# Audio tower: output product and layer 3 with activations stationary, shared layer 2 on four tiles, a second bank for projections

## The diff under test

The output product and layer 3 are turned round: the activations are the stationary operand, the weights are streamed, and the result comes out with windows on partitions; `attn_out_T`, `result_T` and both copies are gone. The shared expert's layer 2 has contractions of 64 rows; its four products go to four tiles of 64 x 64 and to two banks, and ScalarE reads both banks in one instruction. The second projections of groups 1 and 2 use bank 7. The split rows `xs` hold each half once instead of twice, and the transposes read it twice. Two one-element activations ahead of ScalarE's sigmoid and softplus are dropped, and some steps of the attention stage move by one place.

```diff
+        def y_bank(g, k):
+            return 7 if k == 1 and g in (1, 2) else 6
 ...
             def x_transpose(g):
+                if g in (2, 3):
+                    pe.wait_ge(y_lo, 2 * g - 2)
 ...
-                        t = nc.tensor.transpose(xt[R * c:R * c + R, i, 0:P], xs[:, 4 * g + i, R * c:R * c + R],
+                        t = nc.tensor.transpose(xt[R * c:R * c + R, i, 0:P], xs[:, 4 * g + i, R * (c % 2):R * (c % 2) + R],
 ...
             def y_project(g, k):
-                if g == 1 and k == 0:
+                if g == 1:
                     pe.wait_ge(packed, 2)
                 else:
-                    pe.wait_ge(y_lo, 2 * g + k - 2)
+                    pe.wait_ge(y_lo, 2 if g == 2 else 2 * g + k - 2)
 ...
             def attn_out(g):
                 pe.wait_ge(z_cp, 4 * g + 4)
-                for half in range(2):
-                    for c in range(2):
-                        for o in range(2):
-                            at = F * c + R * o
-                            z = ZS[:, g % 2, half, :].rearrange("p (b c n) -> p b c n", b=2, c=2)[:, :, c, :]
-                            last = mm(ps[at:at + R, 7, 0:TB].rearrange("p (b n) -> p b n", b=2),
-                                      outW[:, half, R * o:R * o + R], z, start=(half == 0), stop=(half == 1))
+                for t in range(4):
+                    for half in range(2):
+                        for c in range(4):
+                            q0, q1 = R * c, min(R * c + R, P)
+                            last = mm(ps[q0:q1, 7, t * F:(t + 1) * F], ZS[:, g % 2, half, t * P + q0:t * P + q1],
+                                      outW[:, half, :], start=(half == 0), stop=(half == 1))
                 last.then_inc(ao_mm, 1)
-            def attn_out_T(g):
 ...
             def layer2(g, k):
-                n = 3 * g + k
-                if n >= 2:
-                    pe.wait_ge(l2_act, n - 1)
+                if g >= 1 and k == 0:
+                    pe.wait_ge(l2_act, 3 * g)
 ...
                 else:
+                    pe.wait_ge(l2_act, 3 * g + 2)
                     pe.wait_ge(l1_dve, 2 * g + 2)
-                    for c in range(2):
-                        for m in range(2):
-                            at = WF["w2s"][0] + c * 128 + F * m
-                            o = ps[F * m:F * m + F, 3 + n % 2, 0:TG].rearrange("p (b c n) -> p b c n", b=2, c=2)
-                            last = mm(o[:, :, c, :], wf[:, at:at + F],
-                                      H1[:, g % 2, E, 0:TB].rearrange("p (b n) -> p b n", b=2),
-                                      start=True, stop=True)
+                    for m in range(2):
+                        for c in range(2):
+                            at = WF["w2s"][0] + F * m
+                            last = mm(ps[F * m:F * m + F, 3 + c, 0:TB], wf[F * c:F * c + F, at:at + F],
+                                      H1[F * c:F * c + F, g % 2, E, 0:TB], start=True, stop=True)
 ...
             def layer3(g):
-                for c in range(2):
-                    o = ps[F * c:F * c + F, OUT_BANK[g], 0:TB].rearrange("p (b n) -> p b n", b=2)
-                    mm(o, b3s[:, c * F:(c + 1) * F], WT[:, 2 * g:2 * g + 2, :], start=True, stop=False)
-                for k in range(3):
-                    for c in range(2):
-                        o = ps[F * c:F * c + F, OUT_BANK[g], 0:TB].rearrange("p (b n) -> p b n", b=2)
-                        r = H2[:, g % 2, k, :].rearrange("p (b c n) -> p b c n", b=2, c=2)[:, :, c, :]
-                        last = mm(o, wf[:, WF["w3"][0] + k * F:WF["w3"][0] + (k + 1) * F], r,
-                                  start=False, stop=(k == 2))
+                for t in range(4):
+                    b, c = divmod(t, 2)
+                    for q0, q1 in ((0, F), (F, P)):
+                        mm(ps[q0:q1, OUT_BANK[g], t * F:(t + 1) * F], WT[:, 2 * g + b, q0:q1], b3s[:, c * F:(c + 1) * F],
+                           start=True, stop=False)
+                    for k in range(3):
+                        for q0, q1 in ((0, F), (F, P)):
+                            last = mm(ps[q0:q1, OUT_BANK[g], t * F:(t + 1) * F],
+                                      H2[:, g % 2, k, t * P + q0:t * P + q1],
+                                      wf[:, WF["w3"][0] + k * F:WF["w3"][0] + (k + 1) * F],
+                                      start=False, stop=(k == 2))
                 last.then_inc(l3_mm, 1)
-            def result_T(g):
 ...
-            def ao_take(g):
 ...
-                v.tensor_copy(AO[:], ps[:, 7, 0:TB]).then_inc(ao_cp, 1)
 ...
-            def fo_take(g):
 ...
-                v.tensor_copy(FO[:, g % 2, :], ps[:, OUT_BANK[g], 0:TB]).then_inc(fo_cp, 1)
 ...
             def finish(g):
-                dve.wait_ge(to_mm, g + 1)
+                dve.wait_ge(l3_mm, g + 1)
 ...
-            fn(idle[:, 2:3], idle[:, 0:1], ACT.Sigmoid)
-            fn(idle[:, 3:4], idle[:, 0:1], ACT.Softplus)
```

More of the change, by code:

```diff
@@ L56, in columns @@
     return out, at
-CF, NCF = columns([("interp", 128), ("ident", 128), ("dft", 128), ("fold4", 128), ("minus_low", 1)])
+CF, NCF = columns([("interp", 128), ("dft", 128), ("fold4", 128), ("minus_low", 1)])
 CH, NCH = columns([("ident", 128), ("spread", 4 * 128)])
 WA, NWA = columns([("q", H * F), ("k", H * F), ("v", H * F), ("o", H * F)])
-WF, NWF = columns([("w1", E * 128 + F), ("gate", E), ("w2", E * F), ("w2s", 2 * 128), ("w3", 3 * F),
+WF, NWF = columns([("w1", E * 128 + F), ("gate", E), ("w2", E * F), ("w2s", 128), ("w3", 3 * F),
                    ("b1", E + 1), ("b2", 3), ("gb", E), ("b3", 2 * F)])
@@ L136, in build @@
         xn = sb("xn", [P, NB * 2, R])
-        xs = sb("xs", [P, NB * 2, 4 * R], F16)
+        xs = sb("xs", [P, NB * 2, 2 * R], F16)
         half_neg = sb("half_neg", [128, 2 * NB])
         warm = sb("warm", [128, 128], F16)
-        idle = sb("idle", [1, 5])
+        idle = sb("idle", [1, 3])
         wqT = sb("wqT", [128, H // 2, 128])
@@ L202, in build @@
         s_mm, s_act, z_mm, z_cp = (sem(s) for s in ("s_mm", "s_act", "z_mm", "z_cp"))
-        ao_mm, ao_cp, ta_mm, h2_done = (sem(s) for s in ("ao_mm", "ao_cp", "ta_mm", "h2_done"))
+        ao_mm, h2_done = (sem(s) for s in ("ao_mm", "h2_done"))
         mirrored, packed = sem("mirrored"), sem("packed")
@@ L210, in build @@
         l1_mm, l1_act, l1_dve, l2_mm, l2_act = (sem(s) for s in ("l1_mm", "l1_act", "l1_dve", "l2_mm", "l2_act"))
-        wb_mm, mix_done, l3_mm, fo_cp, to_mm, res_done = (
-            sem(s) for s in ("wb_mm", "mix_done", "l3_mm", "fo_cp", "to_mm", "res_done"))
+        wb_mm, mix_done, l3_mm, res_done = (
+            sem(s) for s in ("wb_mm", "mix_done", "l3_mm", "res_done"))
         out_done = [sem("out_done0"), sem("out_done1")]
@@ L353, in y_project @@
                 pe.wait_ge(xt_cp, g + 1)
-                if g == 1 and k == 0:
+                if g == 1:
                     pe.wait_ge(packed, 2)
                 else:
-                    pe.wait_ge(y_lo, 2 * g + k - 2)
+                    pe.wait_ge(y_lo, 2 if g == 2 else 2 * g + k - 2)
                 for i in range(4):
-                    last = mm(ps[R * i:R * i + R, 6, 0:TG], scoreP[:, k, i, :], XT[:, g % 3, :],
+                    last = mm(ps[R * i:R * i + R, y_bank(g, k), 0:TG], scoreP[:, k, i, :], XT[:, g % 3, :],
                               start=True, stop=True)
@@ L490, in _ @@
                     y_project(2, n - 7)
-                if t == (3 if g == 1 else 0) and 1 <= g < NG - 2:
+                if t == (3 if g == 1 else 1) and 1 <= g < NG - 2:
                     x_transpose(g + 2)
-                if t == (4 if g == 1 else 1) and 1 <= g < NG - 2:
+                if t == (4 if g == 1 else 2) and 1 <= g < NG - 2:
                     y_project(g + 2, 0)
-                if t == (5 if g == 1 else 3) and 1 <= g < NG - 2:
+                if t == (5 if g == 1 else 4) and 1 <= g < NG - 2:
                     y_project(g + 2, 1)
-                if t == (4 if g == 1 else 2) and g >= 1:
+                if t == (4 if g == 1 else 3) and g >= 1:
                     if g + 2 < NG:
@@ L504, in _ @@
                     attn_out(g - 1)
-                if t == (7 if g == 1 else 4) and g >= 1:
-                    attn_out_T(g - 1)
                 if t == 7 and g >= 2:
@@ L544, in layer2 @@
                         e = 2 * k + j
-                        last = mm(ps[F * j:F * j + F, 3 + n % 2, 0:TG],
+                        last = mm(ps[F * j:F * j + F, 3 + k, 0:TG],
                                   wf[:, WF["w2"][0] + e * F:WF["w2"][0] + (e + 1) * F], H1[:, g % 2, e, :],
@@ L577, in layer3 @@
                     pe.wait_ge(res_done, g)
-                for c in range(2):
-                    o = ps[F * c:F * c + F, OUT_BANK[g], 0:TB].rearrange("p (b n) -> p b n", b=2)
-                    mm(o, b3s[:, c * F:(c + 1) * F], WT[:, 2 * g:2 * g + 2, :], start=True, stop=False)
-                for k in range(3):
-                    for c in range(2):
```

(60 more changed lines are left out.)

25 lines of the change are left out of this document (1 added, 24 removed).

## What the kernel has to compute

```python
h = tok(x)                                   # (16, 250 windows, 64)
# attention, sigmoid instead of softmax, 8 heads, over a signal's windows
q, k, v = (ln(h) @ W for W in (Wq, Wk, Wv))
attn = sigmoid(einsum('bifh,bjfh->bijh', q, k) * 8.0)
h = h + relu(einsum('bijh,bjfh->bifh', attn, v).reshape(b * s, f * h) @ Wo)
# feed-forward: x = ln(h)
shared = relu(relu(x @ sW1 + sb1) @ sW2 + sb2) @ sW3 + sb3     # 64 -> 64 -> 128 -> 64
expert = relu(relu(x @ eW1 + eb1) @ eW2 + eb2) @ eW3 + eb3     # 4 of 64 -> 128 -> 64 -> 64
out = h + shared + sum over the best 2 experts of weight * expert
```

## The kernel as it stood

| | |
|---|---|
| time, median of 3 runs | 176.49 us (175.88 to 179.6) |
| the profiled execution's own time | 176.44 us |
| its span | 174.6 us |
| busy: TensorE (PE) | 158.1 us, 91% |
| busy: ScalarE (ACT) | 115.1 us, 66% |
| busy: VectorE (DVE) | 116.5 us, 67% |
| share of TensorE in the chain that ended last | 70% |
| stages in the trace | tokens to about 30 us, attention to about 108, feed-forward to 171 |

### Profiler output for the unedited kernel

One profiled execution on the slowest core, in us unless ns is written; L12 is line 12 of the kernel. 1 busy time (PEld: TensorE's weight loads), 2 busy tenths in 40 slices (PEclk: granted clock), 3 DMA queues, 4 the chain that ended last, 5 costly groups with the idle time before them and its releaser, 6 DMA issues.

```text
span 174.6 us, 5624 instructions
## 1 busy us (share of the span) xinstructions
PE 158.1 (91%) x2296; PEld 92.3 (53%) x2296; DVE 116.5 (67%) x293; ACT 115.1 (66%) x158; POOL 52.4 (30%) x94
## 2 busy tenths in 40 slices
PE   7898664699899999999999999999999989999980
PEld 2378322344455566565665574454655746556450
DVE  2397998757988878686854859876388765454520
ACT  2398974769777887979797977457265634555400
POOL 4000029781564872827061523425000000000000
PEclk9999889879999999999999999999999999999998
DMA  4920000065197768586757000000001001011012
GB/s 147 203 101 0 4 0 0 25 180 152 64 235 179 179 194 207 163 211 179 182 162 198 5 4 0 4 0 0 6 0 35 18 11 33 0 29 29 4 32 56
DMA packets 14697, 14.10 MB, mean 81 GB/s; under 512 B 1288, under 2 KB 14444, under 8 KB 14608
## 3 DMA queue, kind: packets, MB, share of 16 engines
q1 hardware_dynamic: 14240, 13.32, 29.0%
q10 hardware_dynamic: 432, 0.43, 0.8%
HBM read 9.14 MB, written 4.60 MB: 79 GB/s over the span
## 4 chain that ended last, share of the span: by engine, by line
PE 70%; DVE 16%; ACT 6%; DMA 3%; issue 2%; DVEq 0%; ACTq 0%
PE ps L416 16%; PE ps L396 13%; PE ps L526 6%; PE ps L545 6%; PE ps L585 5%; PE ps L554 4%; PE ps L428 3%; DMA area<-x_in 3%; PE ps L387 3%; PE ps L594 2%; PE ps L570 2%; PE ps L437 2%; PE ps L359 2%; PE ps L348 1%; PE ps L462 1%
## 5 line engine op out<-in xcount | busy, mean ns | idle before, releaser
L1156 ACT ACTIVATE probs<-ps 125x1000 f32<-125x1000 f32 x64 | 62.0, 1004 | 12.5 <-PE ps L396 9.1
L416 PE MATMUL ps<-probs,xn 124*32 124x250 f32 (+1 forms) x512 | 39.5, 380 | 0.3 <-DVE ZS L806 0.3
L396 PE MATMUL ps<-YS,XT 128*32 128x500 f16 x448 | 34.3, 375 | 0.0
L416 PEld LDWEIGHTS ps<-probs,xn 124*32 124x32 f32 (+1 forms) x512 | 16.3, 110 | 11.7 <-issue 1.1
L1182 ACT ACTIVATE H2r<-ps,wf 128x500 f32<-128x500 f32 x16 | 10.8, 676 | 13.9 <-PE ps L545 13.9
L806 DVE COPY ZS<-ps 128x250 f32<-128x250 f32 x32 | 13.3, 416 | 7.7 <-PE ps L416 7.7
L1014 DVE TENSOR_TENSOR area<-H2r,ps 128x500 f32<-128x500 f32 x16 | 10.8, 674 | 9.5 <-ACT H2r L1182 8.9
L1173 ACT ACTIVATE area<-ps,wf 128x500 f32<-128x500 f32 x24 | 15.9, 672 | 1.5 <-PE ps L526 1.5
L545 PE MATMUL ps<-area,wf 128*64 128x500 f32 x64 | 16.2, 585 | 0.0
L1211 POOL TENSOR_TENSOR norm<-norm,half_neg 125x4 f32<-125x4 f32 (+1 forms) x5 | 6.9, 1396 | 29.3 <-DVE norm L759 29.3
L396 PEld LDWEIGHTS ps<-YS,XT 128*32 128x32 f16 x448 | 11.7, 96 | 7.3 <-ACT probs L1156 2.6
(11 more groups left out here) (159 smaller groups left out, 267.3 us busy)
## 6 DMA issues: line engine op xcount, KB each, us to landing
YS<-y_stage SPq DMA_DIRECT2D x56, 125.0 KB, 3.1
y_stage<-YP SPq DMA_DIRECT2D x14, 250.0 KB, 3.4
tower_out<-res SPq DMA_DIRECT2D x8, 124.0 KB
wf<-wf_in SPq DMA_DIRECT2D x1, 712.0 KB, 9.0
wa<-wa_in SPq DMA_DIRECT2D x1, 512.0 KB, 8.2
area<-x_in SPq DMA_DIRECT2D x1, 210.9 KB
cf<-cf_in ACTq DMA_DIRECT2D x1, 192.5 KB, 2.9
ch<-ch_in ACTq DMA_DIRECT2D x1, 160.0 KB, 3.5
```

The lines of the kernel that those rows point to most:

```text
L396: last = mm(ps[k0:k1, 2 * (n % 2) + j, 0:TG].rearrange("p (h n) -> p h n", h=2), XT[:, g % 3, (2 * bb + cj) * P + k0:(2 * bb + cj) * P + k ...
L416: last = mm(ps[R * hh:R * hh + R, 4 + bb, half * TB:(half + 1) * TB], xn[0:keys, 4 * g + 2 * bb + cj, :], probs[0:keys, n % 3, hh, :], sta ...
L1156: fn(probs[:, n % 3].rearrange("p (j h) n -> p j (h n)", j=2), ps[0:P, 2 * (n % 2):2 * (n % 2) + 2, 0:TG], ACT.Sigmoid, scale=SCORE_SCALE) ...
```

## On the chip

New time over old: 0.960, so faster.

The changed kernel takes 169.18 us (median of 4 runs, 168.07 to 170.33) against 176.34 us for the kernel before; the ratio is 0.960, with a 95% interval of 0.952 to 0.969. The kernel before took 175.88 to 179.6 us in four runs. The prediction was 166.5 us with a range of 163 to 170.5. The profiled execution took 168.07 us, the fastest of the four, with a span of 166.3 us.

A forecast was written before the change was run, and what follows sets the result against it. TensorE was taken to bound the kernel where the change acts. Gains of 3.4 (layer 2), 2.4 (layer 3), 2.8 (output product), 0.9 (end), 1.0 and 0.3 (start) sum to 10.8, less about 0.8: 166.5 us, range 163 to 170.5.

The forecast's parts named there:

- layer 2: Shared expert, feed-forward stage: on four tiles at once it streams half as long, 0.42 us less a group, 3.4 in eight.
- the output product: Attention stage: keeps 0.85 us and loses the transposing 0.44 a group; 3.4 us, cut to 2.8 for ScalarE and VectorE pace.
- layer 3 with the end of the kernel: Feed-forward stage and kernel end: turned layer 3 saves 2.4 us, one copy and one wait fewer at the end 0.9.
- short matmuls load their weights side by side in column tiles: Output product: line 328's 16 short matmuls at 23 ns each, 13 at full clock, were read as streaming alone.
- The rival: Column tiles take turns loading: output product 1.7 us, layer 3 3.0, kernel near 184 us; no separate chance, slower overall 0.04.
- keeps 0.3 of the 0.44 us: Layer 3, per group: weight loads at 60 ns against 53 of streaming cost some 24 x 7 ns of the 0.44 saved.
- The end: End of the kernel: one copy and one wait fewer, 0.9 us by the trace.
- the forecast's layer 3 term: Feed-forward stage: layer 3 keeps its streaming and loses the transposing product, less weight loads; 2.4 us in all.
- all new waits: Whole kernel: a deduction of about 0.8 us from the summed gain of 10.8.
- the second bank: Kernel start: the second projection no longer waits 1.6 us for its bank, worth about 1.0 before ScalarE binds.
- the halved split: Kernel start: the halved split gains 0.3 us.

## Looking back

### Why the prediction held in its total and where it missed

The prediction forecast 166.5 us, 10 us less; the kernel takes 169.18, 7.2 us less (ratio 0.960). The time lies in the range and the direction is right. The main cause of the gain is layer 3 turned round: with it put back alone the kernel took 171.48 us (ratio to before 0.974), and its feed-forward stage 64.98 us in place of 61.19. So it accounts for 3.8 of the 8.4 us between the two traces. The total came within the range because the terms missed in both directions: layer 2 and the output product gave much less than forecast, layer 3 with the end of the kernel 0.5 us more.

- **TensorE bounds the kernel, and short matmuls load their weights side by side in column tiles.** Right for the pace of the products and for the feed-forward stage; in attention TensorE came to wait, as told below. The forecast was 0.85 us for the output product, from a stretch of 16 short products that had run at 13 ns each at full clock; it takes 0.90, for 64 instructions 14 ns each. The rival, tiles that take turns at loading (1.7 us), is refuted. The 13 ns were read with luck: the granted clock was taken as 0.59, the mean of a stretch that goes on behind the products, but over the products themselves it was 0.50 (22.97 to 23.32 us, last figure but two), and the 23 ns came from starts that are not even but come four at a time. The starts in one column tile are 107 ns apart, so 27 ns an instruction on four tiles at the lower level and 13 at the upper.

```profile
22.97:23.32 0.35, 0.35 (x16) 0.35 (x16) 0.32 (x2) 0.35 (x1) 0.00 (x0) 0.50 0.00 0
```

- **Layer 3 is bound by loading 64 weight columns, 60 ns against 53 of streaming, and keeps 0.3 of the 0.44 us.** The mechanism held. Within a column tile the starts of the new instructions are 56 ns apart with 61 weight columns and 58 with 64, though both stream 64 columns, so the pace follows the weights. Layer 3 takes 1.63 us where 1.82 stood, so 0.19 a group was kept. The bias product ahead of each of the four blocks accounts for the rest: it and the first float32 product behind it take 113 ns of a tile's time (33 + 80), against 56 for an ordinary product, so the bias costs 0.23 us a group where it was 0.11.
- **The end loses one copy and one wait, 0.9 us.** Too small. With layer 3 put back alone the stretch from the last two layers 3 to the end of the span was 9.41 us, in the changed kernel 7.49: 1.9 us, since two turnings (0.45 and 0.68 us), a copy of 0.42 and two waits had stood there with nothing to hide behind. These turnings belong to the forecast's layer 3 term of 2.4; that term and the end together were forecast at 3.3 us and measured at 3.8. This made up for part of what others lost.
- **Layer 2 of the shared expert streams half as long, 0.42 us a group, 3.4 in all.** This is the step that failed most. It went from 0.84 to 0.70 us; with the old form put back alone the kernel took 169.97 us, 0.8 more, and the feed-forward stage 62.53 us, 1.3 more. The streaming did halve: issuing the new products twice added only 0.42 us. What was left out is the change of tile shape, from 128 rows by 64 columns to 64 by 64 and back, 0.16 us on entering and 0.12 on leaving. The page "TensorEngine Tiling (Array Packing)" of the Trainium skill, section "Key Properties", says that a change of the tiling mode drains TensorE; this trace agrees, with those two figures. A price of this kind also stood in the chain before the change, as this stretch shows: 16 transposes on 32-column tiles (line 449), 0.22 us in the attention stage, took 0.33 between the shared expert's layer 2 and a layer 1, and the four instructions of that layer 1 0.54 where 0.42 is usual.

```profile
116.43 0.84 PE ps L554 x8
117.28 0.33 PE ps L449 x16
117.61 0.54 PE ps L526 x4
```

- **The output product saves 0.4 us a group, 2.8 in all.** The product did get 0.39 us shorter, but groups 2 to 7 gained 1.0 us together. Three things took the rest. A group free of stops went from 8.95 to 8.6 or 8.7 us, 0.23 to 0.36 and not 0.39; group 6 did not move in any kernel (9.4 to 9.6 us); and in groups 4 and 5 TensorE waited for the staged projections, and the groups took about 1.2 us more than undisturbed ones. This third part belongs to the one execution: with layer 2 put back or issued twice, and the same attention code, groups 2 to 7 took 53.74 and 53.63 us, 1.9 and 2.0 less than before, but group 1 was 0.7 and 0.6 us longer than in the changed kernel. The forecast took off 0.8 us for all new waits. The waits for the staged projections, none before, are 3.2 us in the changed kernel, 2.2 of them at the starts of groups 1 and 2. SyncE's queue had little room before: from the first write of a group to its first read it needs 3.2 to 4.8 us, since the writes must land, and the reads take about another 4.6, so that in the changed kernel the writes of groups 3 to 7 follow each other at 8.1 to 9.6 us; TensorE wanted 9.0 us a group before and wants 8.7 now. That this is why the waits came is argued from these figures and not shown: with the queue reordered so that it doesn't stand still, the two first waits stayed at 2.6 us, there were none from group 4 on, as in four kernels without the new order, and TensorE stopped elsewhere; the kernel took 170.42 us.
- **The start gains about 1.0 us by the second bank and 0.3 by the halved split.** The profiled execution gives 0.86 us to the first scores and 1.18 in group 0, near the forecast in sum, but partly by luck. In the nine traces of kernels with the halved split the first scores begin at 29.1 to 31.0 us, with a median of 29.6 against 29.98 before, so 0.3 us cannot be told from the spread. With the bank put back, TensorE again idled 1.56 us and then ran at a granted clock of 0.88 over group 0 in place of 1.00; the group took 12.59 us in place of 11.19 and the kernel 170.04 us. In two traces that keep the second bank, part of group 0 ran at the lower level all the same, and it took 11.90 and 12.12 us. So the bank removes the wait; how much of it the kernel gains depends on the clock, which the forecast left out.

Added up, by the traces: 5.37 us in the feed-forward stage, 1.0 in groups 2 to 7, 2.0 up to the end of group 0. Put back one at a time, layer 3 with its end is worth 3.8 us of that stage, the four tiles 1.3 and the last output product 0.6, which is 0.4 more than all together. The sum of the stretches is 8.4 us, 1.2 more than the medians give, since the profiled execution was the fastest of its kernel.

### What to carry to other kernels

When a product's result has to be turned anyway, hold the activations still and stream the weights: many short matmuls cost their streaming as long as loading the weights of a tile takes no longer than streaming through it (14 ns an instruction on four tiles here; with 64 weight columns it was 58 against 53), and the gain is largest at the end of the kernel, where copy and turning stand in a row. Before giving a product tiles of another shape than its neighbours', read from the chain what a change of shape costs there (0.1 to 0.16 us each way here) and set it against the streaming that is saved. When the bounding engine gets faster, add up the round trip of every queue that feeds it; one that was just hidden can become the next wait (none here before, 1.5 to 3.3 us in the traces after that keep the transfers). And compare stages across all traces at hand before a wait in one of them is given a cause.

### What the runs showed of the hardware

- 56 to 58 ns from one start to the next in a column tile with 61 or 64 float32 weight columns and 64 moving columns, two tiles side by side; 14 ns an instruction with 32 weight columns on four tiles.
- From 128-row, 64-column tiles to 64 by 64 cost 0.16 us and back 0.12; to 32-column transposes 0.11 and back 0.12.
- A write whose outermost dimension was 4 took 4.69 us to issue in place of 0.53, and with the reads' at 2 the kernel went from 169 to 288 us with the same bytes into SBUF.
- TensorE stopped for 0.8 us between two matmuls with no semaphore between them, inside the turned output product, in two of the seven traces that have it (three stops); what for is open.
- After 1.56 us without work in group 0 the granted clock fell to its lower level (1.2 in place of 2.4 GHz) for part of the group: eight matmuls of the same kind took 1.09 us in place of 0.64. In two other kernels, without that wait, it stood at the lower level in group 0 as well; what decides between them is open.
